# Eight routed experts at the end of a 256-row block: the group-input product as one stacked fp32r pass, and three down-weight transposes placed around the output products

## The diff under test

The mask-up weights and the softmax rows of each group are stacked as 24 rows (weights: high, high, low; softmax: high, low, high), transposed group by group in `route`, and multiplied as fp32r in one pass. In the experts the three down banks of the next expert, which stood in one run ahead of the output products, are issued one behind the group-input product and two between the two output products; VectorE makes the next group input ahead of the third down bank's low part. The loops over experts are written out.

```diff
@@ route @@
-        gmask = p.sb("group_rows", [E, FG])
-        softT = p.sb("group_softmax_T", [E, LQ])
+        sst = p.sb("group_softmax_stack", [P, QT * FG, 3, GS], F32R)
+        mst = p.sb("mask_up_stack", [P, MC * FG, 3, GS], F32R)
...
# ScalarE
-            act.activation(keep.muT[0:E, :], ps_g[3][0:E, :], ACT.Copy).then_inc(keep.muT_ready, 1)
+            for part in range(2):
+                act.activation(mst[:, :, part, :], mu[:].rearrange("p c g i -> p (c g) i"), ACT.Copy).then_inc(s["muh_ready"], 1)
...
+            def masks(groups):
+                for g in groups:
+                    act.wait_ge(s["muT_ps"], g + 1)
+                    act.activation(keep.muT[0:3 * GS, g, :], ps_g[2 + g % 2][0:3 * GS, :], ACT.Copy).then_inc(keep.muT_ready, 1)
...
# VectorE
-            for g in range(FG):
-                dve.tensor_scalar(keep.softz[0:E, g * LQ:(g + 1) * LQ], softT[:], gmask[:, g:g + 1], None, ALU.mult).then_inc(keep.softz_ready, 1)
+            dve.tensor_tensor(sst[:, :, 1, :], soft[:], two_part(sst[:, :, 0, :]), ALU.subtract).then_inc(s["softl_ready"], 1)
...
+            for n in (1, 3):
+                dve.wait_ge(s["softT_ps"], n + 1)
+                dve.tensor_copy(keep.softz[0:3 * GS, 2 * n:2 * n + 2, :], ps_s[n][0:3 * GS, :].rearrange("p (g l) -> p g l", g=2)).then_inc(keep.softz_ready, 1)
...
# TensorE
+            def turn_masks(g):
+                if g >= 2:
+                    pe.wait_ge(keep.muT_ready, g - 1)
+                for c in range(MC):
+                    last = pe.transpose(ps_g[2 + g % 2][0:3 * GS, c * P:(c + 1) * P], two_part(mst[:, c * FG + g, :, :]).rearrange("p k i -> p (k i)"), keep.ident[:])
+                last.then_inc(s["muT_ps"], 1)
...
+            for n in range(4):
+                for g in (2 * n, 2 * n + 1):
+                    for t in range(QT):
+                        at = (g - 2 * n) * LQ + t * P
+                        last = pe.transpose(ps_s[n][0:3 * GS, at:at + P], two_part(sst[:, t * FG + g, :, :]).rearrange("p k i -> p (k i)"), keep.ident[:])
+                last.then_inc(s["softT_ps"], 1)
@@ experts @@
# VectorE, turn (the two low parts in each of three gate/up steps stay)
-                for _ in ahead:
-                    pass
                 if more:
                     inputs(g + 1)
+                next(ahead, None)
                 for t in range(QT):
+                    if t == QT - 1:
+                        for _ in ahead:
+                            pass
                     dve.wait_ge(s["y_ps"], g * QT + t + 1)
...
# TensorE, inputs
-                    last = pe.matmul(ps_x[:, c, :], keep.muT[:, c * P:(c + 1) * P], keep.softz[:, bass.ts(g, LQ)], start=True, stop=True)
+                    last = pe.matmul(ps_x[:, c, :], keep.muT[:, g, c * P:(c + 1) * P], keep.softz[:, g, :], start=True, stop=True)
# TensorE, turn
                 if more:
                     inputs(g + 1)
-                for _ in ahead:
-                    pass
+                next(ahead, None)
                 for t in range(QT):
+                    if t == QT - 1:
+                        for _ in ahead:
+                            pass
...
-            with pe.Fori(1, FG // 2 - 1) as i:
-                for j in range(2):
-                    turn(2 * i + j, j, i, True)
-            turn(FG - 2, 0, FG // 2 - 1, True)
-            turn(FG - 1, 1, FG // 2 - 1, False)
+            for g in range(FG):
+                turn(g, g % 2, g + 1 < FG)
@@ declare_experts @@
-    keep.muT = f.sb("mask_up_T", [P, DM])
-    keep.softz = f.sb("group_softmax_rows", [P, FG * LQ])
+    keep.muT = f.sb("mask_up_rows_T", [P, FG, DM], F32R)
+    keep.softz = f.sb("group_softmax_rows", [P, FG, LQ], F32R)
```

More of the change, by code:

```diff
@@ L1610, in route @@
         gsum = p.sb("group_sum", [P, QT * FG])
-        gmask = p.sb("group_rows", [E, FG])
-        softT = p.sb("group_softmax_T", [E, LQ])
+        sst = p.sb("group_softmax_stack", [P, QT * FG, 3, GS], F32R)
+        mst = p.sb("mask_up_stack", [P, MC * FG, 3, GS], F32R)
         ps_h = [p.ps(f"ps_h{i}", [P, DM]) for i in range(2)]
         ps_g = [p.ps(f"ps_gt{i}", [P, DM]) for i in range(4)]
-        names = ("gw_in mu_in idx_in pool_c masks row_ready var_h rstd_h hn_ready hT_ps hT_ready gwT_ps gwT_ready lg_ps lgm_ready "
-                 "exp_ready we_ready weT_ps weT_ready pick_ready flat_ps fsub_ready fexp_ready soft_ready softT_ps softT_ready muT_ps "
-                 "softz_ready zero_ready")
+        ps_s = [ps_h[0], ps_h[1], ps_g[0], ps_g[1]]
+        names = ("gw_in mu_in idx_in pool_c row_ready var_h rstd_h hn_ready hT_ps hT_ready gwT_ps gwT_ready lg_ps lgm_ready "
+                 "exp_ready we_ready weT_ps weT_ready pick_ready flat_ps fsub_ready fexp_ready softh_ready softl_ready muT_ps "
+                 "softT_ps muh_ready mul_ready zero_ready")
         s = {n: p.sem("r_" + n) for n in names.split()}
@@ L1636, in _ @@
             pool.tensor_copy(rowf[:], row[:]).then_inc(s["row_ready"], 1)
[L1637 to L1646, removed]
+            pool.memset(two_part(keep.muT[:]), 0.0).then_inc(s["zero_ready"], 1)
+            pool.memset(two_part(keep.softz[:]), 0.0).then_inc(s["zero_ready"], 1)
         @block.scalar
@@ L1652, in _ @@
             act.activation(gwT[:], ps_g[0][:, 0:MC * E].rearrange("p (c e) -> p c e", c=MC), ACT.Copy).then_inc(s["gwT_ready"], 1)
-            act.wait_ge(s["muT_ps"], 1)
-            act.activation(keep.muT[0:E, :], ps_g[3][0:E, :], ACT.Copy).then_inc(keep.muT_ready, 1)
+            act.wait_ge(s["mu_in"], 16 * MC)
+            for part in range(2):
+                act.activation(mst[:, :, part, :], mu[:].rearrange("p c g i -> p (c g) i"), ACT.Copy).then_inc(s["muh_ready"], 1)
             steps(first, 2)
@@ L1658, in _ @@
                 act.activation(keep.hT[:, 2 * i:2 * i + 2, :], ps_h[i][:].rearrange("p (c l) -> p c l", c=2), ACT.Copy).then_inc(s["hT_ready"], 1)
+            act.wait_ge(s["zero_ready"], 2)
+            def masks(groups):
+                for g in groups:
+                    act.wait_ge(s["muT_ps"], g + 1)
+                    act.activation(keep.muT[0:3 * GS, g, :], ps_g[2 + g % 2][0:3 * GS, :], ACT.Copy).then_inc(keep.muT_ready, 1)
+            masks(range(0, 2))
             steps(first, 2)
@@ L1661, in _ @@
             act.activation(sc[:], sc[:], ACT.Exp).then_inc(s["exp_ready"], 1)
+            masks(range(2, 4))
             steps(first, 2)
+            masks(range(4, FG))
             act.wait_ge(s["weT_ps"], 1)
@@ L1667, in _ @@
             act.activation(soft[:], soft[:], ACT.Exp).then_inc(s["fexp_ready"], 1)
+            act.wait_ge(s["softh_ready"], 1)
+            act.activation(sst[:, :, 2, :], two_part(sst[:, :, 0, :]), ACT.Copy).then_inc(s["softl_ready"], 1)
+            act.wait_ge(s["zero_ready"], 2)
+            for n in (0, 2):
+                act.wait_ge(s["softT_ps"], n + 1)
+                act.activation(keep.softz[0:3 * GS, 2 * n:2 * n + 2, :], ps_s[n][0:3 * GS, :].rearrange("p (g l) -> p g l", g=2), ACT.Copy).then_inc(keep.softz_ready, 1)
             steps(first, NT)
@@ L1681, in _ @@
                 dve.tensor_scalar(hn[:, t, :], keep.x1[:, t, :], aggr[:, t, 0:1], hr[:, t:t + 1], ALU.subtract, ALU.mult).then_inc(s["hn_ready"], 1)
+            dve.wait_ge(s["muh_ready"], 1)
+            dve.tensor_tensor(mst[:, :, 2, :], mu[:].rearrange("p c g i -> p (c g) i"), two_part(mst[:, :, 0, :]), ALU.subtract).then_inc(s["mul_ready"], 1)
             steps(first, 2)
@@ L1717, in _ @@
             link(dve.reciprocal(gsum[:], gsum[:]))
[L1718 to L1723, removed]
-            for g in range(FG):
-                dve.tensor_scalar(keep.softz[0:E, g * LQ:(g + 1) * LQ], softT[:], gmask[:, g:g + 1], None, ALU.mult).then_inc(keep.softz_ready, 1)
+            dve.tensor_tensor(sst[:, :, 0, :], soft[:], bc(gsum[:], 2, GS), ALU.mult).then_inc(s["softh_ready"], 1)
+            link(dve.tensor_tensor(soft[:], soft[:], bc(gsum[:], 2, GS), ALU.mult))
+            dve.wait_ge(s["softh_ready"], 1)
+            dve.tensor_tensor(sst[:, :, 1, :], soft[:], two_part(sst[:, :, 0, :]), ALU.subtract).then_inc(s["softl_ready"], 1)
+            dve.wait_ge(s["zero_ready"], 2)
+            for n in (1, 3):
+                dve.wait_ge(s["softT_ps"], n + 1)
+                dve.tensor_copy(keep.softz[0:3 * GS, 2 * n:2 * n + 2, :], ps_s[n][0:3 * GS, :].rearrange("p (g l) -> p g l", g=2)).then_inc(keep.softz_ready, 1)
             steps(first, NT)
-            dve.wait_ge(s["zero_ready"], 1)
         @block.tensor
@@ L1747, in _ @@
                     last.then_inc(s["hT_ps"], 1)
+            pe.wait_ge(s["muh_ready"], 2)
+            pe.wait_ge(s["mul_ready"], 1)
+            turn_masks(0)
+            turn_masks(1)
             steps(first, 2)
@@ L1754, in _ @@
             last.then_inc(s["lg_ps"], 1)
+            turn_masks(2)
+            turn_masks(3)
             steps(first, 2)
+            for g in range(4, FG):
+                turn_masks(g)
```

(41 more changed lines are left out.)

## What the kernel has to compute

```python
scores = jax.nn.softmax(x @ gate_w.T, axis=-1)
topk_w, topk_idx = jax.lax.top_k(scores, TOP_K)
w_e = jnp.zeros((N, E)).at[jnp.arange(N)[:, None], topk_idx].add(topk_w)
flat = w_e[:, inv_map]                       # (256, 8 groups, 8)
scalar = flat.sum(-1)
soft = jax.nn.softmax(jnp.where(flat == 0, NEG_INF, flat), axis=-1)
xg = x[:, None, :] + jnp.einsum('ngi,ghi->ngh', soft, mask_up_w)
g = jnp.einsum('ngh,gih->ngi', xg, gate_proj_w)
u = jnp.einsum('ngh,gih->ngi', xg, up_proj_w)
d = jnp.einsum('ngi,ghi->ngh', jax.nn.silu(g) * u, down_proj_w)
y = jnp.einsum('ng,ngh->nh', scalar, d)
```

## Where the time went without the edit

| what | value |
|---|---|
| time, median of 3 runs | 907.35 us (906.45 to 912.19) |
| profiled execution: its span | 901.2 us |
| busy share of the span: TensorE, VectorE, ScalarE | 83%, 63%, 41% |
| 700 to 743 us (end of the mixer, routing): TensorE busy, granted clock | 26.76 us of 43, 0.68 |
| 782 to 802 us (one expert): TensorE busy, granted clock | 19.02 us of 20, 1.00 |
| group-input product of one expert to that of the next (777.45 to 796.79 us) | 19.34 us |

### One profiled run, no edit

One profiled execution on the slowest core, in us unless ns is written; L12 is line 12 of the kernel. 1 busy time (PEld: TensorE's weight loads), 2 busy tenths in 40 slices (PEclk: granted clock), 3 DMA queues, 4 the chain that ended last, 5 costly groups with the idle time before them and its releaser, 6 DMA issues. The chain is left out here.

```text
span 901.2 us, 15416 instructions
## 1 busy us (share of the span) xinstructions
PE 746.3 (83%) x5193; PEld 540.5 (60%) x5193; DVE 569.3 (63%) x1242; ACT 368.5 (41%) x694; POOL 187.3 (21%) x169
## 2 busy tenths in 40 slices
PE   3758749998999889799979999557969658999997
PEld 2347625775557755457745554256835447888886
DVE  3863975689856887366896661327673356766664
ACT  2241614455654555344555555014533123334330
POOL 2011513312343123232224445003000200000000
PEclk9877957998999988699989999768989769999999
DMA  9620144211552114532017520122560112443300
GB/s 310 225 82 31 36 99 100 58 30 36 147 155 56 31 36 112 147 76 56 21 36 223 149 53 1 31 44 71 175 192 1 14 38 85 132 132 97 96 1 24
DMA packets 47308, 77.48 MB, mean 86 GB/s; under 512 B 15024, under 2 KB 27328, under 8 KB 47008
## 3 DMA queue, kind: packets, MB, share of 16 engines
q1 hardware_dynamic: 45328, 73.78, 29.4%
q10 hardware_dynamic: 1904, 2.74, 0.9%
HBM read 39.80 MB, written 5.24 MB: 50 GB/s over the span
## 5 line engine op out<-in xcount | busy, mean ns | idle before, releaser
L846 DVE TENSOR_REDUCE row_max<-ps_m 128x1 f32<-128x512 f32 (+1 forms) x256 | 167.6, 682 | 86.2 <-PE ps_m L944 86.2
L686 POOL TENSOR_TENSOR probs_pair_sum<-probs 128x512 f32<-128x512 f32 x112 | 142.6, 1280 | 304.1 <-PE ps_o L988 185.5
L746 ACT ACTIVATE probs<-ps_e 128x512 f32<-128x512 f32 x240 | 140.6, 598 | 123.3 <-PE ps_e L961 112.2
L944 PE MATMUL ps_m<-k_stack,q_group 96*128 96x512 f32 (+1 forms) x256 | 116.6, 478 | 14.6 <-DVE row_max L846 8.2
L961 PEld LDWEIGHTS ps_e<-q_group,k_stack 98*128 98x128 f32 (+1 forms) x512 | 92.9, 202 | 56.0 <-issue 40.3
L961 PE MATMUL ps_e<-q_group,k_stack 98*128 98x256 f32 (+1 forms) x512 | 114.1, 313 | 6.7 <-issue 4.4
L975 PE MATMUL ps_o<-probs,v 128*32 128x256 f32 (+1 forms) x1024 | 96.2, 415 | 0.2 <-ACT probs L750 0.2
L923 PE MATMUL ps_kv<-w_group,ctx_T_hi 128*128 128x256 f32 x448 | 83.8, 289 | 10.7 <-ACT v_new L703 8.3
L944 PEld LDWEIGHTS ps_m<-k_stack,q_group 96*128 96x128 f32 x256 | 50.3, 205 | 54.7 <-DVE row_max L846 34.1
L923 PEld LDWEIGHTS ps_kv<-w_group,ctx_T_hi 128*128 128x128 f32 x448 | 67.3, 193 | 16.7 <-ACT v_new L703 12.8
L703 ACT ACTIVATE v_new<-ps_kv 128x256 f32<-128x256 f32 x48 | 18.4, 384 | 70.1 <-DVE k_centred L788 70.1
(11 more groups left out here) (344 smaller groups left out, 1371.3 us busy)
## 6 DMA issues: line engine op xcount, KB each, us to landing
k_stack<-k_T_hi SPq DMA_DIRECT2D x128, 128.0 KB, 2.4
k_stack<-k_T_lo SPq DMA_DIRECT2D x64, 128.0 KB, 2.4
v<-v_new SPq DMA_DIRECT2D x12, 512.0 KB, 3.9
down_rows<-L_ffn_down_proj_w SPq DMA_DIRECT2D x8, 704.0 KB, 7.1
w_in_rows<-L_attn_W_in SPq DMA_DIRECT2D x18, 256.0 KB, 2.7
ctx_in<-ctx SPq DMA_DIRECT2D x8, 512.0 KB, 13.0
gate_rows<-L_ffn_gate_proj_w SPq DMA_DIRECT2D x8, 512.0 KB, 4.0
up_rows<-L_ffn_up_proj_w SPq DMA_DIRECT2D x8, 512.0 KB, 5.3
```

The costliest lines, as they stand in the source:

```text
L686: pool.tensor_tensor(prs[:, pair % 2, :], pr[:, (u - 1) % PR].rearrange("p t l -> p (t l)"), pr[:, u % PR].rearrange("p t l -> p (t l)"), ...
L746: act.activation(pr[:, u % PR].rearrange("p t l -> p (t l)"), ps_e[u % 2][:], ACT.Exp).then_inc(s["p_ready"], 1)
L846: dve.reduce_max(mx[:, t, kb:kb + 1], ps_m[u % 2][:, 0:keys_in(kb)], AX.X).then_inc(s["mx_ready"], 1)
L944: pe.matmul(ps_m[u % 2][:, 0:m], qg[0:3 * HD, h, t * P:(t + 1) * P], kst[h % 2][0:3 * HD, kb * BK:kb * BK + m], start=True, stop=True).the ...
```

## Forecast, written ahead of the run

The prediction took the expert loop to be bound by nearly full TensorE with VectorE's chain just behind; +5 us there and +3 less 2 us in routing gave about +6 us, 913 us; it predicted 914 us, range 905 to 928.

## On the chip

The edit cost 1.3% of the run time.

The changed kernel takes 919.99 us (median of 4 runs, 919.25 to 921.97) against 908.22 us for the kernel before beside it: a ratio of 1.013, 95% interval 1.0086 to 1.0174, so some 12 us slower.

The account below looks back on a forecast made before the run.

Parts of the forecast that it names:

- VectorE's chain ends just behind TensorE, so a saving on TensorE alone is worth little: Expert loop: group input's low part ends at 786.34 us, first gate product starts at 786.56 us; TensorE savings need shorter VectorE chain.
- The new order makes the period 20.0 us, 0.7 us more, seven times: Expert loop: period of about 20.0 us against 19.34 us, +5 us over seven turns.
- the 0.2 us forecast: Expert loop: the group input starts within 0.2 us of where it does in the kernel before.
- about 2.5 us forecast: Expert loop: TensorE idles about 2.5 us before each expert's gate products.
- Where the extra time comes from: Expert loop: second bank turned behind first output product (2.1 us); third bank's subtraction (0.69 us) behind group input, then another 0.4 us.
- the 1.1 us I gave it: Expert loop: third bank's subtraction behind the group input, 0.69 us, then next gate product and second gate bank's transposes, 0.4 us.
- The longer idle of TensorE may lower its clock: Before each expert's gate products: three microseconds at half clock per expert would bring 924 us; strongest slower case, no separate chance.
- The routing stage: three microseconds more for the small transposes, two less for the first product: Routing stage: 48 small transposes and twelve evacuations replace masking, +3 us; first input product at low clock, 2 us less.
- 914 us: Whole kernel: predicted time 914 us, range 905 to 928 us; the terms summed to about +6 us, 913 us.
- slower by over 1%: Whole kernel: outcome slower by over 1%, chance 0.45.
- within 1%: Whole kernel: outcome within 1% of the kernel before, chance 0.47.

## Looking back

### Why the prediction was right in sign and partly wrong in reason

**The main cause.** The change made the kernel 1.3% slower (919.99 against 908.22 us) because TensorE turns the second and third down-weight banks of the next expert only behind the first output product. VectorE's program has the second bank's low part (what it subtracts from the turned weights while they stand in PSUM) ahead of the next group input, so the group input waits too, and the next gate products behind it: in one turn of the changed kernel VectorE sat idle 1.85 us until that bank was there. The comparisons are made without the zero fills that the change brings. With the three banks put back ahead of the output products on TensorE alone, the period, from one expert's group input to the next, fell from 20.0 us in the undisturbed turns and 21.4 us in the stretched ones to 18.70 us in all but the first, and the time to 899.54 us (0.991 of the kernel before); with VectorE's order alone put back it stayed at 912.97 us (1.007). Without the fills the bank order is worth 13.5 us (913.17 against 899.72 us, run side by side). A second cause, 5 to 6 us, is two larger zero fills on GpSimd that hold up VectorE's normalisation in the routing stage: taken away under the old bank order they gave 6.4 us (906.08 to 899.72 us), and put alone into the kernel before they cost 5.2 us (906.15 to 911.34 us). The rest of the change, the fp32r product with its stacking and the loops written out, is a gain of 6 to 8 us (906.15 to 899.72 us and 907.45 to 899.54 us); what each of them gives is not shown.

Point by point:

- *VectorE's chain ends just behind TensorE, so a saving on TensorE alone is worth little.* Right as a reading of the turn, too pessimistic as a rule: under the old order the fp32r product, with the loops written out, brought the period from 19.34 to 18.70 us. VectorE had idled 0.57 us ahead of the first down bank's low part, and behind the shorter product it did not: the group input started 4.92 us behind its product in place of 5.68 us. I had put no number on that gain, since I took the two halves of the change together.
- *The new order makes the period 20.0 us, 0.7 us more, seven times.* Right: the undisturbed turns took 20.01 to 20.02 us. The group input started 5.57 us behind its product against 5.68 us before, within the 0.2 us forecast, and TensorE's wait was 2.29 us (about 2.5 us forecast). I had followed the waits with durations of the profile alone, and that was enough.
- *Where the extra time comes from.* I gave two reasons in one chain: the second bank behind the output product, and the third low part behind the group input. The first is the cause; the second counts only on top of it, and for less than the 1.1 us I gave it (0.69 us for the low part, 0.4 us behind it). With VectorE's half of the new order kept and TensorE's undone, the third low part still came behind the group input, and the period was 18.70 us: it ended while TensorE was in the output products and cost nothing. With TensorE's half kept and VectorE's undone, the undisturbed period was 19.64 to 19.71 us, 0.3 us below the 20.0 us of both.
- *The longer idle of TensorE may lower its clock.* I gave it as the strongest way to be clearly slower, three microseconds at half clock in every turn. It came, but not in every turn: two of the six turns behind the first in the changed kernel's profile were 1.3 to 1.4 us longer (21.27 and 21.42 us), with a granted clock of 0.68 and 0.65 at the start, behind a wait of 2.29 us; the other turns with the same wait kept 1.00. Without the fills it was three of six. With the three banks ahead of the output products, where TensorE has no such wait, no turn after the first was stretched. This is why the order costs 13 us: without the fills its six turns behind the first took 124.14 us against 112.20 us, 1.3 us more in each and some 1.4 us more again in each of three stretched ones. Why some turns lost the clock and others with the same wait did not is not shown.
- *The routing stage: three microseconds more for the small transposes, two less for the first product.* This step failed: +1 us was forecast. The stage, to the first group input, grew by 7.5 us, and not by the transposes: without the fills it was 1.3 us shorter than before the change. I had not set the two fills on GpSimd (3.50 and 1.80 us, at the time of the normalisation) against VectorE at all, because GpSimd was far off the critical path. The normalisation took 9.43 us in place of 1.00 us, and TensorE waited 7.65 us for it.
- *914 us.* The sum, +6 us, was half of the +12 us measured; the term that was missing is the stall of the normalisation, and the clock came on top in part. That the result still lay in the range is luck in part: the width that I had left for the clock also took in a stall that I had not seen. For slower by over 1%, which came, I had given 0.45, a little less than for within 1%.

### What to carry to other kernels

When work on an in-order engine is moved behind something longer, ask first which other engine has its result early in its own program: one bank's transposes, moved 2 us later on TensorE, stopped VectorE in front of a longer piece that everything else waited for. Instructions of an idle engine are not free because that engine is idle: a zero fill on GpSimd beside a short VectorE instruction on the critical path cost 5 to 6 us here, and a contraction over the rows in use needs no zeros at all. Two independent edits in one change should be timed apart; here one half, the stacked fp32r product with the loops written out, was a gain of 6 to 8 us that the other half and a side effect hid.

### What the runs showed of the hardware that was not expected

- A VectorE `tensor_scalar` over 128x512 f32 that takes 0.54 us ran 3.93 and 5.58 us beside GpSimd's cast and two fills, and in all three profiles with fills GpSimd's cast, 0.47 us alone, is recorded with 3.85 us or more. Without the fills the same cast and the two `tensor_scalar` overlap and neither is delayed (0.47 us, and 1.00 us for both). So with fills behind the cast, work of both engines is held up. The records do not resolve what held the cast and the first `tensor_scalar` for 3.4 us; the second `tensor_scalar` ended when the fills did. In the kernel with a semaphore wait between the fills, it ended after the first one (3.84 us in place of 5.58 us).
- The Trainium skill, "SBUF — State Buffer", section "Who interferes with whom", says that VectorE and GpSimd share one pair of ports, that `tensor_scalar` can take it, and that the second to come is blocked for the whole instruction. The second `tensor_scalar`, which ended only with the fills, agrees. The first does not follow from it: it began 0.11 us ahead of the cast, and 3.9 us ahead of the first fill, and was held up all the same (3.93 us in place of 0.54 us). That ports and not something else are shared is not visible in a trace.
- The same section of the Trainium skill says that a VectorE instruction with one SBUF input outside its two-port modes does not contend with GpSimd. Whether these instructions ran in such a mode no run here shows; they took 0.54 us for 512 elements, and the cast `x_group_hi` of the same kernel 0.69 us for 1024, but the times do not go by the elements alone (a `tensor_scalar` over 64 elements took 0.25 us), which leaves the rate open.
- A wait of 2.29 us in front of the gate products was followed by a lower granted clock of TensorE (0.68 and 0.65, a mix of 1.2 and 2.4 GHz) in two of six turns, and not in the other four of the same kernel.
